# Mixture-of-experts rows gathered by token and accumulated in memory, and one loop over token tiles for two layer norms and the latents, in an eight-core two-layer transformer kernel

**Trace summary.** How to read it: one execution, slowest core, us unless ns; L and a number is a source line. 1 busy time by engine, 2 the same in 40 slices (tenths; PEclk the granted TensorE clock), 3 DMA queues, 4 the chain that set the end, 5 groups by cost and what they waited for, 6 DMA issues and landing times.

```text
span 3562.5 us, 45889 instructions; the slowest of 8 cores (3529.0 to 3562.5 us)
## 1 busy us (share of the span) xinstructions
PE 2874.8 (81%) x15953; PEld 1514.2 (43%) x16236; DVE 1031.4 (29%) x1487; ACT 1256.2 (35%) x1909; POOL 828.1 (23%) x852
## 2 busy tenths in 40 slices
PE   5479878764999899989999999431789988979984
PEld 5423322232666566666666666110321222234442
DVE  3234322240000000000000000377464545433553
ACT  2135266501222222222222222011456777605541
POOL 0210000016555454545555553111000000000000
PEclk7589865686999999999999999655986787789997
DMA  9820100058398992939298510654210000080004
GB/s 306 150 48 1 29 1 1 24 185 148 62 189 146 158 177 53 178 54 201 49 187 155 105 37 13 201 178 138 33 25 1 1 1 1 3 241 24 1 15 151
DMA packets 173378, 326.89 MB, mean 92 GB/s; under 512 B 83084, under 2 KB 84348, under 8 KB 172518
## 3 DMA queue, kind: packets, MB, share of 16 engines
q0 software_dynamic: 124016, 179.56, 29.6%
q1 hardware_dynamic: 49142, 144.38, 12.1%
HBM read 893.75 MB, written 86.51 MB: 275 GB/s over the span
## 4 chain that ended last, share of the span: by engine, by line
PE 63%; issue 10%; DVE 8%; DMA 7%; ACT 5%; DVEq 2%; another core or an unknown queue 1%; ACTq 1%; POOL 1%; SPq 1%; POOLq 0%
PE psC L918 10%; PE psB L903 7%; PE psA L903 7%; PE psD L918 5%; DMA w1t<-moe_w,cstf 3%; PE psB L1114 2%; DMA x_mid<-xw 2%; PE psA L772 2%; ACT pbuf L1292 2%; PE psB L772 2%; PE psC L747 1%; PE psA L1027 1%; PE psD L838 1%; PE psD L1042 1%
## 5 line engine op out<-in xcount | busy, mean ns | idle before, releaser
L918 PE MATMUL psC<-xT,w1t 128*128 128x256 bf16 x3928 | 516.6, 275 | 66.8 <-DMA w1t<-moe_w,cstf 54.0
L657 POOL DMA_INDIRECT w2t<-moe_w,cstf x368 | 364.9, 992 | 532.4 <-PE psB L903 319.0
L1239 ACT ACTIVATE h1r<-psC,bias 128x256 bf16<-128x256 f32 x491 | 232.0, 474 | 696.9 <-PE psC L918 630.7
L918 PEld LDWEIGHTS psC<-xT,w1t 128*128 128x128 bf16 x3928 | 386.0, 99 | 215.3 <-issue 73.1
L903 PE MATMUL psA<-w2t,h1r 128*128 128x512 bf16 x1380 | 421.2, 382 | 50.0 <-DVE yst L1587 45.3
L903 PE MATMUL psB<-w2t,h1r 128*128 128x512 bf16 x1392 | 424.2, 382 | 4.2
L653 POOL DMA_INDIRECT w1t<-moe_w,cstf x368 | 364.9, 992 | 112.1 <-issue 111.8
L1573 DVE COPY xT<-psD 128x1024 bf16<-128x1024 bf16 x46 | 31.8, 691 | 924.8 <-PE psD L891 892.2
L918 PE MATMUL psD<-xT,w1t 128*128 128x256 bf16 x1960 | 257.7, 275 | 20.1 <-ACT h1r L1239 13.9
L1239 ACT ACTIVATE h1r<-psD,bias 128x256 bf16<-128x256 f32 x245 | 116.2, 474 | 364.0 <-PE psD L918 300.8
L918 PEld LDWEIGHTS psD<-xT,w1t 128*128 128x128 bf16 x1960 | 192.6, 99 | 94.1 <-issue 23.0
(11 more groups left out here) (477 smaller groups left out, 4398.6 us busy)
## 6 DMA issues: line engine op xcount, KB each, us to landing
y_sorted<-yst SPq DMA_DIRECT2D x46, 512.0 KB
x_sorted<-zrow SPq DMA_DIRECT2D x46, 256.0 KB, 3.8
xrw<-x_sorted SPq DMA_DIRECT2D x46, 256.0 KB
xtf<-x SPq DMA_DIRECT2D x4, 2048.0 KB, 21.3
xn_rows<-scrf SPq DMA_DIRECT2D x16, 512.0 KB, 8.1
fx<-x SPq DMA_DIRECT2D x16, 512.0 KB, 5.1
x_mid<-fx SPq DMA_DIRECT2D x16, 512.0 KB, 3.7
xtf<-x_mid SPq DMA_DIRECT2D x16, 512.0 KB
```

The lines of the kernel that those rows point to most:

```text
L657: e.indirect_dma_start(out=w2t.ap()[:, 2048 * g:2048 * g + 2048], out_offset=None, in_=di["moe_w2"], in_offset=off, bounds_check=last_row, ...
L918: ins = e.matmul(up_ps(n), w1s(fc, kc), xTs(b, kc), start=(kc == 0), stop=(kc == 7))
L1239: e.activation(out=h1r[n % 8].ap(), in_=up_ps(n), func=AF.Gelu, bias=bias3.ap()[:, n:n + 1], scale=1.0).then_inc(sem("gelu"), 1)
```

**Starting point.**

| what | value |
|---|---|
| median time of 3 runs | 3564.69 us (3551.76 to 3898.39) |
| the profiled execution's own time | 3564.05 us |
| its span (slowest core, 2) | 3562.5 us; the cores lie from 3529.0 to 3562.5 us |
| TensorE matmul busy | 2874.8 us (81%) |
| ScalarE, VectorE, GpSimd busy | 1256.2, 1031.4, 828.1 us |
| mean granted TensorE clock, core 2 | 0.846 |
| bytes moved by DMA | 326.89 MB; mean 92 GB/s |

**Computes.**

```python
x = L0_attn_x
xn = _layernorm(x)
x = x + _L0_attn_ref(xn, ...) + _L0_ffn_ref(xn, ...)
xn = _layernorm(x)
x = x + _L1_attn_ref(xn, ...) + _L1_ffn_ref(xn, ...)

def _L0_ffn_ref(hidden_states, Wr, br, W1, b1, W2, b2, ln_w, ln_b):
    import jax, jax.numpy as jnp
    import numpy as np
    E = 8
    TOP_K = 2
    H = 1024
    F = 4096
    LN_EPS = 1e-12
    bsz, seqlen, h = hidden_states.shape
    x = hidden_states.reshape(-1, h)
    logits = x @ Wr.T + br
    topk_vals, topk_idx = jax.lax.top_k(logits, TOP_K)
    topk_w = jax.nn.softmax(topk_vals, axis=-1)
    out = jnp.zeros_like(x)
    for e in range(E):
        cw = jnp.sum(topk_w * (topk_idx == e), axis=-1)
        y = jax.nn.gelu(x @ W1[e].T + b1[e], approximate=False) @ W2[e].T + b2[e]
        out = out + cw[:, None] * y
    z = out + x
    mu = jnp.mean(z, axis=-1, keepdims=True)
    var = jnp.mean(jnp.square(z - mu), axis=-1, keepdims=True)
    z = (z - mu) * jax.lax.rsqrt(var + LN_EPS) * ln_w + ln_b
    return z.reshape(bsz, seqlen, h)

def _L1_attn_ref(x, W_DQ, W_UQ, W_QR, W_DKV, W_UK, W_UV, W_KR, W_O):
    c_q = x @ W_DQ
    c_kv = x @ W_DKV
    Kr = rope((x @ W_KR)[:, None, :, :])
    ...
```

**Patch.** x_sorted, its zero fill and y_sorted go. In their place a small tensor, slot_rows, holds for each of the 5888 slots its token and its weight; slots without a token point to one of 256 spare rows, with weight 0. GpSimd scatters the 32 columns of (token, weight) pairs instead of the rows. The normed rows are kept in f32 with 256 spare rows, and one DMA copies them to z_rows, the start value of the sum. In the block loop GpSimd now also issues, for each block, two gathers of 128 token rows from xn_rows, one gather of the expert's bias row, and two indirect DMAs that add the weighted results to z_rows; VectorE multiplies by the weight and adds the weighted bias as it evacuates PSUM. The block's weights lie in 16 separate tiles for each matrix. Behind barrier 3 one loop over four groups of four tiles replaces the three stages: SyncE loads z and x_mid into eight buffers each, VectorE and ScalarE do both layer norms, TensorE the transposes, the latents and the rotary key of the group; barriers 4 and 5 go. The norm's bias is added to the attention's output bias earlier. The core of the diff ("..." marks what is left out):

```diff
+    d["slot0"] = cc(np.stack([T + np.arange(NSLOT, dtype=np.float32) % 256, np.zeros(NSLOT, np.float32)], axis=1))
...
-    xs_d = nc.dram_tensor("x_sorted", [NSLOT, D], BF16, kind="Internal").ap()
-    y_d = nc.dram_tensor("y_sorted", [NSLOT, D], F32, kind="Internal").ap()
-    xn_d = nc.dram_tensor("xn_rows", [T, D], F32, kind="Internal").ap()
+    tk_d = nc.dram_tensor("slot_rows", [NSLOT, 2], F32, kind="Internal").ap()
+    xn_d = nc.dram_tensor("xn_rows", [T + 256, D], F32, kind="Internal").ap()
+    z_d = nc.dram_tensor("z_rows", [T + 256, D], F32, kind="Internal").ap()
...
+    def g_lat(which, oc, tt):
+        return 6 * tt + 2 * which + oc
...
+    def bank_no(g):
+        return g % 6 if g < 24 else g % 8
...
+        e.dma_start(out=tk_d, in_=di["slot0"]).then_inc(sem("tk_0"), 16)
         e.wait_ge(sem("eps"), 1)
-        for k in range(2 * NBK):
-            e.dma_start(out=xs_d[128 * k:128 * k + 128, :], in_=zrow.ap()).then_inc(sem("zf"), 16)
+        for k in range(2):
+            e.dma_start(out=xn_d[T + 128 * k:T + 128 * k + 128, :], in_=zrow.ap()).then_inc(sem("xn_st"), 16)
         for i in range(NT):
             e.wait_ge(sem("ln0_ap"), i + 1)
             e.dma_start(out=xn_d[128 * i:128 * i + 128, :], in_=acc_t(i)).then_inc(sem("xn_st"), 16)
-        e.wait_ge(sem("xn_st"), 16 * NT)
+        e.wait_ge(sem("xn_st"), 16 * (NT + 2))
         barrier(e, 1)
+        e.dma_start(out=z_d, in_=xn_d).then_inc(sem("z_0"), 16)
+        e.dma_start(out=tks3, in_=tk_d.rearrange("(s p) c -> p s c", p=128)).then_inc(sem("tk_l"), 16)
...
-        for b in range(NBK):
...
         barrier(e, 3)
-        e.dma_start(out=row4.ap()[0:1, 0:1024], in_=di["moe_lnw"]).then_inc(sem("c4"), 16)
...
+        e.dma_start(out=lnw4.ap(), in_=di["moe_lnw"]).then_inc(sem("c4"), 16)
+        for i in range(NT + 8):
+            if i >= 8:
+                e.wait_ge(sem("xres"), i - 7)
+                e.dma_start(out=xm_d[128 * (i - 8):128 * (i - 8) + 128, :], in_=xm4[i % 8].ap()).then_inc(
+                    sem("xr_st%d" % (i % 8)), 16)
+            if i < NT:
+                if i >= 8:
+                    e.wait_ge(sem("zs"), i - 7)
+                e.dma_start(out=z4[i % 8].ap(), in_=z_d[128 * i:128 * i + 128, :]).then_inc(sem("zx%d" % (i % 8)), 16)
+                if i >= 8:
+                    e.wait_ge(sem("xr_st%d" % (i % 8)), 16)
+                    e.wait_ge(sem("ln1_ap"), i - 7)
+                e.dma_start(out=xm4[i % 8].ap(), in_=xm_d[128 * i:128 * i + 128, :]).then_inc(sem("zx%d" % (i % 8)), 16)
+            if i == 3:
+                e.dma_start(out=cost.ap(), in_=di["cos_t"]).then_inc(sem("tbl"), 16)
+                e.dma_start(out=sint.ap(), in_=di["sin_t"]).then_inc(sem("tbl"), 16)
+        for k in range(8):
+            e.wait_ge(sem("xr_st%d" % k), 32)
+        e.drain().then_inc(sem("xm_done"), 1)
...
-        e.wait_ge(sem("zf"), 16 * 2 * NBK)
+        e.wait_ge(sem("tk_0"), 16)
         e.wait_ge(sem("route"), 1)
-        for i in range(NT):
...
+        for j in range(2 * NT):
+            e.indirect_dma_start(out=tk_d, out_offset=bass.IndirectOffsetOnAxis(slots[:, j:j + 1], 0),
+                                 in_=sct.ap()[:, 2 * j:2 * j + 2], in_offset=None).then_inc(sem("tk_s"), 16)
+        e.wait_ge(sem("tk_s"), 16 * 2 * NT)
...
+        e.wait_ge(sem("z_0"), 16)
+        e.wait_ge(sem("tki"), 1)
+        def rows_in(b):
+            for t in range(2):
+                k = 2 * (b % 2) + t
+                if b >= 2:
+                    e.wait_ge(sem("x_tp"), 2 * (b - 2) + t + 1)
+                e.indirect_dma_start(out=xrw[k].ap(), out_offset=None, in_=xn_d,
+                                     in_offset=bass.IndirectOffsetOnAxis(tki[:, 2 * b + t:2 * b + t + 1], 0)).then_inc(
+                    sem("xrw%d" % k), 16)
+            if b >= 2:
+                e.wait_ge(sem("b2w"), 2 * (b - 1))
+            e.indirect_dma_start(out=b2t[b % 2].ap(), out_offset=None, in_=di["moe_b2"],
+                                 in_offset=bass.IndirectOffsetOnAxis(ebi[:, b:b + 1], 0)).then_inc(sem("b2t%d" % (b % 2)), 16)
+        def rows_out(b):
+            for t in range(2):
+                k = 2 * (b % 2) + t
+                e.wait_ge(sem("y_cp"), 2 * b + t + 1)
+                if b >= 1 and t == 0:
+                    for t_ in range(2):
+                        e.wait_ge(sem("yst%d" % (2 * ((b - 1) % 2) + t_)), 16 * ((b - 1) // 2 + 1))
+                e.indirect_dma_start(out=z_d, out_offset=bass.IndirectOffsetOnAxis(tki[:, 2 * b + t:2 * b + t + 1], 0),
+                                     in_=yst[k].ap(), in_offset=None, compute_op=OP.add).then_inc(sem("yst%d" % k), 16)
+        rows_in(0)
         for b in range(NBK):
             for g in range(16):
                 off = bass.IndirectOffsetOnAxis(widx[:, 16 * b + g:16 * b + g + 1], 0)
                 if b > 0:
                     e.wait_ge(sem("up_mm"), 32 * (b - 1) + 2 * g + 2)
-                e.indirect_dma_start(out=w1t.ap()[:, 2048 * g:2048 * g + 2048], out_offset=None, in_=di["moe_w1"],
+                e.indirect_dma_start(out=w1g[g].ap(), out_offset=None, in_=di["moe_w1"],
                                      in_offset=off, bounds_check=last_row, oob_is_err=False).then_inc(sem("w1_%d" % (g // 2)), 16)
                 if b > 0:
                     e.wait_ge(sem("down_mm"), 32 * (b - 1) + 2 * g + 2)
-                e.indirect_dma_start(out=w2t.ap()[:, 2048 * g:2048 * g + 2048], out_offset=None, in_=di["moe_w2"],
+                e.indirect_dma_start(out=w2g[g].ap(), out_offset=None, in_=di["moe_w2"],
                                      in_offset=off, bounds_check=last_row, oob_is_err=False).then_inc(sem("w2_%d" % (g // 2)), 16)
+            if b + 1 < NBK:
+                rows_in(b + 1)
+            if b >= 1:
+                rows_out(b - 1)
+            if b == 1:
+                e.dma_start(out=wdq.ap().rearrange("p (k o) -> p k o", k=8), in_=di["l1_wdq"]).then_inc(sem("lw1"), 16)
+                e.dma_start(out=wdkv.ap().rearrange("p (k o) -> p k o", k=8), in_=di["l1_wdkv"]).then_inc(sem("lw1"), 16)
+                for v in range(2):
+                    e.dma_start(out=wkr[v].ap().rearrange("p (k o) -> p k o", k=8), in_=di["l1_wkr"][v]).then_inc(sem("lw1"), 16)
+        rows_out(NBK - 1)
+        for k in range(4):
+            e.wait_ge(sem("yst%d" % k), 16 * ((NBK + 1 - k // 2) // 2))
         barrier(e, 3)
-        for i in range(NT):
...
+        e.wait_ge(sem("zx3"), 32)
         e.dma_start(out=wuq.ap().rearrange("p (k o) -> p k o", k=2), in_=di["l1_wuq"]).then_inc(sem("lw2"), 16)
         for b in range(2):
             e.dma_start(out=wqr[b].ap().rearrange("p (k o) -> p k o", k=2), in_=di["l1_wqr"][b]).then_inc(sem("lw2"), 16)
-        e.dma_start(out=mskt.ap(), in_=di["l1_mask"]).then_inc(sem("msk"), 16)
-        barrier(e, 5)
         e.dma_start(out=wuk.ap().rearrange("p (k o) -> p k o", k=2), in_=di["l1_wuk"]).then_inc(sem("lw3"), 16)
         e.dma_start(out=wuv.ap().rearrange("p (k o) -> p k o", k=2), in_=di["l1_wuv"]).then_inc(sem("lw3"), 16)
+        e.dma_start(out=mskt.ap(), in_=di["l1_mask"]).then_inc(sem("msk"), 16)
...
         e.wait_ge(sem("lw1"), 64)
-        for which in range(2):
...
+        for tt in range(4):
+            for i in range(4 * tt, 4 * tt + 4):
+                e.wait_ge(sem("ln1_ap"), i + 1)
+                if i >= 2:
+                    e.wait_ge(sem("ln1_cp"), i - 1)
+                tp1 = half(3, i % 2).bitcast(BF16)
+                for kc in range(8):
+                    ins = e.matmul(tp1[:, 128 * kc:128 * kc + 128], l1r[i % 4].ap()[:, 128 * kc:128 * kc + 128],
+                                   identb.ap(), is_transpose=True, start=True, stop=True)
+                ins.then_inc(sem("ln1_tp"), 1)
+            e.wait_ge(sem("ln1_cp"), 4 * tt + 4)
+            for which in range(2):
+                for oc in range(2):
+                    g = g_lat(which, oc, tt)
                     bank_free(g)
                     w = (wdq, wdkv)[which].ap()
                     for kc in range(8):
                         ins = e.matmul(pbank(g), w[:, 256 * kc + 128 * oc:256 * kc + 128 * oc + 128],
                                        xnt(kc, 512 * tt, 512), start=(kc == 0), stop=(kc == 7))
                     ins.then_inc(sem("pj_mm"), 1)
-        for tt in range(4):
             for v in range(2):
...
-        for i in range(NT):
...
         def read_out(g, dst):
             e.wait_ge(sem("pj_mm"), g + 1)
             e.activation(out=dst, in_=pbank(g), func=AF.Identity, bias=0.0, scale=1.0).then_inc(sem("pj_a"), 1)
-        for which in range(2):
...
+        def root(n):
+            s4 = sm4[(n // 2) % 4].ap()
+            o = 80 * (n % 2)
+            e.wait_ge(sem("ln_st"), n + 1)
+            e.activation(out=s4[:, o + 56:o + 60], in_=s4[:, o + 48:o + 56].rearrange("p (i c) -> p i c", c=2)[:, :, 1], func=AF.Sqrt,
```

(209 more changed lines are left out.)

121 lines of the change are left out of this document (22 added, 99 removed).

**Effect.** New time over old: 1.029, so slower.

The change makes the kernel slower: median 3666.31 us (3654.93 to 3703.65, 4 runs) against 3564.73 us before; the ratio is 1.029, 95% interval 1.0232 to 1.0348. The profiled execution's span is 3653.4 us on its slowest core, core 5.

What follows compares the result with a forecast made beforehand. It took TensorE to bound the block loop, and a VectorE, ScalarE and load chain between barriers the norm stages. 3564 - 163 (norm stages) - 3 (scatter) + 25 (expert changes) + 5 (first block) = about 3430 us, range 3375 to 3500.

Steps and rivals of the forecast that it cites:

- The gain in the norm stages: Norm stages behind the block loop: 323 us up to the rotary key become 160 us, 163 us gained.
- the last evacuation, accumulate and barrier: Between block loop and new norm loop: evacuation, last accumulate and barrier take about 12 us.
- the loop (core 5): New norm loop: first group's loads about 15 us, 16 tiles 108 us, last group's ScalarE, transposes and latents about 25.
- loads and VectorE would be nearly even: New norm loop: about 30 MB of loads and stores fit in some 110 us, nearly even with VectorE.
- the price of the rows' place in the queue: Block loop: next block's rows issued behind this block's weights cost 3 to 5 us at each of seven changes, 25 us.
- The load rate that the prediction used elsewhere: New norm loop: loads move at 284 GB/s, used for the first group's 4 MB and the whole loop's 30 MB.
- The rival that was named: Block loop: weights queue behind slow accumulates, 6 us in each of 23 blocks, 140 us; ends near 3550 us; within 2% 0.10.
- The early scatter's end: Early scatter: keeps its 32 issues; at most 3 us gained, the zero fill being off the path.
- the time before the first block: Ahead of the block loop: 5 us more, from the added indirect DMAs on GpSimd's queue.

**Why the prediction was wrong.**

The main cause of the slowdown: the gathers of the next block's token rows are issued on GpSimd's queue behind the present block's weights, and TensorE stands until they land (eight waits, 208 us, in the block loop of core 0). Issuing them ahead of the weights and changing nothing else brought the kernel from 3666.3 to 3504.5 us, under the 3564.7 us of before; putting the row loads of the kernel before behind its weights, with nothing else changed, brought that kernel from 3564.7 to 3736.6 us.

1. **The gain in the norm stages was right.** The prediction gave 323 us before, 160 us after, 163 us gained. Measured from the last down-projection to the last rotary-key matmul: 324 us before, 165 us after on core 0 and 158 us on core 5. Its parts came out less evenly: 20 us for the last evacuation, accumulate and barrier instead of 12, and 138 us for the loop (core 5) instead of 148. It also said that loads and VectorE would be nearly even; VectorE was busy 90 us of these 138 us and waited 41 us for x_mid tiles.

2. **The step that failed is the price of the rows' place in the queue.** The prediction saw that the rows for the next block are issued behind this block's weights and wanted at its step 16, and that the weights come just in time where the expert changes. From TensorE's small waits (six, up to 5.3 us; it left out two more, up to 5.4 us, in front of another PSUM bank) it took 3 to 5 us for each change, 25 us in all. Measured on core 0: eight waits in the loop, 208 us together, 16 to 38 us each. The waits of before were those for weights, which are wanted over the whole block, the last of them at steps 28 to 31. Rows queued behind the last weight land after that one, but their first tile is wanted 12 to 15 steps earlier. A block without a stall takes 58.5 us in the kernel before (on core 0 its row loads are issued at 993.2 and 1051.7 us), a step 1.8 us, so as an estimate "just in time for the weights" means 22 to 27 us late for the rows. This could have been worked out from the trace of before.

3. **The size of the burst was not worked out.** A change of expert loads 2 matrices x 16 groups x 128 rows x 4096 B = 16.8 MB, and in one of the waits on core 0 (1048 to 1080 us) the DMA engines moved 170 GB/s at a share of 1.04; at that rate it is 99 us, more than one block. A row gather behind it landed 58.4 us after its issue, the quickest one in 4.4 us. The load rate that the prediction used elsewhere, 284 GB/s, was that of plain loads. The Trainium skill, page "DMA: Bandwidth & Descriptors", section "Queues, rings and completion order", says that each DMA engine takes descriptors of one ring in order, and round-robins between rings of different queues packet by packet. The traces agree: in the kernel before, the row loads on SyncE's own queue landed in 4.4 to 16.7 us (core 5), in 15.5 us amid a stream of weights, and the same loads moved behind the weights on GpSimd's queue took up to 54.0 us and made TensorE wait 168 us (core 0).

4. **The rival that was named was real, but a third of its price.** The prediction's own sum had no term for the accumulates. Its way to the other side was that accumulates move slowly and weights queue behind them, 6 us in each of 23 blocks, 140 us. With the rows ahead, taking the accumulate away (the results then overwrite the row that they should add to) saved 47.5 us, about 2 us a block; with the rows behind it changed the end of core 0's loop by 18 us only. With the rows ahead and the accumulates kept the kernel took 3504.5 us, still 60 us under the kernel before.

5. **A stall costs a little more than its length.** TensorE's clock was at half speed (1.2 GHz, granted clock 0.50) at the end of a wait, 0.54 as a mean over it, and 0.76 of full speed in the 10 us behind, in which 58 matmuls went through instead of the 72 of 10 us at full clock. Over the loop of core 5 the mean clock fell from 0.98 to 0.92 and TensorE's busy time rose from 1317 to 1384 us; with the rows ahead it was 0.97 and 1345 us, so 39 of these 67 us came with the long waits. The sum had no term for it.

6. **The smaller terms.** The early scatter's end did not move, where 3 us of gain were expected (the first matmul behind it starts at 200.7 us before, on core 2, and at 201.2 us after, on core 5). For the time before the first block the prediction added 5 us. The block loop's first row gathers had to wait for GpSimd's 23 bias gathers, which left TensorE idle for 40 us in front of the loop, where it had waited about as long for the first weights before; on cores 0 to 3 the first down-projection came 3 to 15 us later. On cores 4 to 7, the slowest core among them, it came 27 to 43 us later, also in the kernel before once its rows were on GpSimd's queue (on three of them); why these cores alone is open. On core 5 that is 43 us against the 5 us of the sum.

Together: 160 to 167 us gained, 216 us (core 0) to 273 us (core 5) lost up to the loop's end, and the slowest core sets the time, so 60 us more on core 0, 108 us on core 5, and about 100 us on the whole.

**What to carry to other kernels.**

When a load moves from one queue to another, ask what stands ahead of it there and when the last of that is wanted, not only whether the total fits. Small loads that are needed early go ahead of the bulk, a block earlier, or on a queue of their own; here the order of two instructions in each block was worth 162 us, as much as a whole stage rewritten. And a trace in which the bulk is "just in time" shows roughly how late anything behind it will be: by the distance between the two deadlines (an estimate of 22 to 27 us here, where the waits of core 0 were 16 to 38 us).

**What the runs showed of the hardware.**

- An indirect DMA of 128 rows of 4 KB that accumulates took GpSimd 1.58 us to issue against 1.08 us for one that only writes, and landed in 8.7 us against 6.0 us (medians, core 0). Without the accumulate in its 46 the kernel took 47.5 us less.
- Indirect gathers of weights, 4 KB a row, kept the DMA engines at a share of 1.03 to 1.06, at 164 to 245 GB/s over stretches of 20 to 30 us, other transfers included; plain loads behind the loop reached 338 GB/s in the kernel before (core 5, 2260 to 2290 us).
- Plain loads of 128 rows of 2 KB on SyncE's queue landed in 4.4 to 16.7 us while GpSimd's queue streamed weights (kernel before, core 5); behind the weights on GpSimd's queue such loads took up to 54.0 us (core 0).
